# The product h = x U of a low-rank layer: native fp32 in four column groups in place of split halves

**Profiler page.** The page is one execution under the profiler, slowest core; times in us unless marked ns, Lnnn a source line. Parts: engine busy times, 40 slices in busy tenths (PEclk is TensorE's granted clock), DMA queues, the critical chain, the costliest instruction groups (busy, mean ns, idle before and its releaser), DMA issues.

```text
span 332.2 us, 4694 instructions
## 1 busy us (share of the span) xinstructions
PE 305.7 (92%) x1521; PEld 238.8 (72%) x1521; DVE 236.2 (71%) x382; ACT 111.2 (33%) x213; POOL 174.8 (53%) x146
## 2 busy tenths in 40 slices
PE   1869998788999999999999999999999999999990
PEld 1734544656777888888888888888888888888870
DVE  0329400999699978686868686868686878787867
ACT  1636312364042424242424242323232323333200
POOL 4000000859647666666666666565656565656564
PEclk9979999999799999999999999999999999999996
DMA  6999999510513544434443444444444443443033
GB/s 179 389 318 390 387 391 366 187 35 1 212 43 134 175 131 160 141 143 131 152 138 146 132 151 136 144 134 153 135 146 134 149 138 147 131 153 136 0 131 124
DMA packets 30237, 55.84 MB, mean 168 GB/s; under 512 B 2167, under 2 KB 11147, under 8 KB 30227
## 3 DMA queue, kind: packets, MB, share of 16 engines
q1 hardware_dynamic: 29947, 55.67, 49.6%
q10 hardware_dynamic: 280, 0.03, 0.2%
HBM read 38.89 MB, written 16.81 MB: 168 GB/s over the span
## 4 chain that ended last, share of the span: by engine, by line
PE 83%; DMA 8%; DVE 5%; POOL 1%; SPq 1%; ACT 1%; issue 1%; DVEq 0%
PE y_ps L819 17%; PE y_ps L821 16%; PE y_ps L820 16%; PE h_ps L787 8%; DMA dec<-in_L_cond_W_dec_dram 8%; PE xt_ps L769 8%; PE xt_ps L796 4%; PE y_ps L733 3%; PE r_ps L804 2%; PE h_ps L804 2%; PE r_ps L837 1%; PE xt_ps L819 1%; PE xt_ps L821 1%; PE xt_ps L820 1%; DVE u_stat L467 1%; DVE y L641 1%
## 5 line engine op out<-in xcount | busy, mean ns | idle before, releaser
L675 POOL TENSOR_TENSOR y<-y,bias_all 128x512 f32<-128x512 f32 x63 | 81.8, 1300 | 93.2 <-DVE y L490 93.2
L819 PE MATMUL y_ps<-w_hi,xm_hi 128*128 128x512 f32 x236 | 95.3, 404 | 3.1 <-DVE y L490 2.2
L821 PE MATMUL y_ps<-w_hi,xm_lo 128*128 128x512 f32 x236 | 93.7, 397 | 0.0
L820 PE MATMUL y_ps<-w_lo,xm_hi 128*128 128x512 f32 x236 | 93.5, 396 | 0.0
L682 POOL TENSOR_TENSOR x<-x,y 128x512 f32<-128x512 f32 x63 | 82.0, 1303 | 1.1 <-DVE y L496 1.1
L819 PEld LDWEIGHTS y_ps<-w_hi,xm_hi 128*128 128x128 f32 x236 | 44.7, 189 | 14.8 <-DVE y L490 2.6
L310 ACT ACTIVATE xt_hi<-xt_ps 128x512 fp32r<-128x512 f32 x60 | 31.2, 603 | 67.2 <-PE xt_ps L769 67.1
L821 PEld LDWEIGHTS y_ps<-w_hi,xm_lo 128*128 128x128 f32 x236 | 44.6, 189 | 10.8
L820 PEld LDWEIGHTS y_ps<-w_lo,xm_hi 128*128 128x128 f32 x236 | 44.8, 190 | 9.8
L490 DVE TENSOR_TENSOR y<-y_ps,d_all 128x512 f32<-128x512 f32 x59 | 40.3, 683 | 10.3 <-PE y_ps L821 10.3
L326 ACT ACTIVATE xm_hi<-xt_ps,tab 128x512 fp32r<-128x512 f32 x60 | 36.6, 690 | 32.4 <-PE xt_ps L796 32.4
(11 more groups left out here) (132 smaller groups left out, 309.7 us busy)
## 6 DMA issues: line engine op xcount, KB each, us to landing
x_in<-in_x_dram SPq DMA_DIRECT2D x15, 1024.0 KB, 7.7
out_dram<-x SPq DMA_DIRECT2D x15, 1024.0 KB, 5.1
dec<-in_L_cond_W_dec_dram SPq DMA_DIRECT2D x14, 1020.0 KB, 12.6
d_all<-d_dram SPq DMA_DIRECT2D x16, 256.0 KB, 3.1
dec<-in_L_cond_W_dec_dram SPq DMA_DIRECT2D x2, 540.0 KB, 10.1
x_in<-in_L_cond_weight_dram SPq DMA_DIRECT2D x1, 1024.0 KB, 8.4
x<-in_x_dram SPq DMA_DIRECT2D x1, 1024.0 KB, 10.6
out_dram<-x SPq DMA_DIRECT2D x3, 256.0 KB, 2.1
```

The costliest lines, as they stand in the source:

```text
L675: eng.tensor_tensor(y[:, t, :], y[:, t, :], bias_all[:, :], ALU.add).then_inc(biased, 1)
L819: eng.matmul(bank, xm_hi[half][:, c, toks], w_hi[:, c, :], start=c == 0, stop=False)
L820: eng.matmul(bank, xm_hi[half][:, c, toks], w_lo[:, c, :], start=False, stop=False)
L821: last = eng.matmul(bank, xm_lo[half][:, c, toks], w_hi[:, c, :], start=False, stop=c == CT - 1)
```

**Timings so far.**

- measured runs: 335.4, 336.14, 336.19 us, median 336.14 us
- span of the profiled execution: 332.2 us
- PE busy: 305.7 us (92%), weight loads 238.8 us (72%)
- DVE, POOL, ACT busy: 236.2 us (71%), 174.8 us (53%), 111.2 us (33%)
- mean granted TensorE clock: 0.982
- chain that ended last: PE 83%, DMA 8%, DVE 5%
- `product_h` (L787): 8% of that chain

**Computes.**

```python
U = (mu @ W_dec + b_dec).reshape(B, IN_DIM + 1, K)     # layer 1, mu = cond_512
param = jnp.einsum('bik,kj->bij', U, V)
weight, bias = param[:, :-1, :], param[:, -1, :]
x = x + (jnp.einsum('bsd,bde->bse', x, weight) + bias[:, None, :])
...
styles = w @ (affine_w * gain).T + affine_b            # layer 2, w = cond_512
ws = weight[None, :, :] * styles[:, None, :]
dcoefs = jax.lax.rsqrt(jnp.sum(ws * ws, axis=2) + 1e-08)
y = jnp.einsum('blc,oc->blo', x * styles[:, None, :], weight) * dcoefs[:, None, :]
x = x + jnp.clip(y + bias, -CLAMP, CLAMP)
```

**Patch.** The x part is not split any more: ScalarE copies the transposed x into `xt` in plain fp32, and `product_h` multiplies it by U itself (`u_now`), with each quarter of the tokens going to its own column group. So h of token quarter g lands in partitions 32g to 32g+31 of the first 128 columns of the bank. The stack of three groups over 512 tokens is then put together by eight small ScalarE copies (two for each quarter) and four small VectorE subtractions. `v_stat` and the stack are used with 96 rows instead of 128, VectorE's `split_xt` and `u_low` are gone, and `prepare` writes one copy of U instead of three. There are two buffers `xt`, one for each parity.

```diff
-            def split_xt(turn, half, tiles=range(CT), hi=xt_hi):
+            def keep_xt(turn, half, tiles=range(CT)):
...
-                    eng.activation(hi[:, c, :], xt_ps[:, c, :], ACT.Identity).then_inc(xt_hi_done, 1)
+                    eng.activation(xt[half][:, c, :], xt_ps[:, c, :], ACT.Identity).then_inc(xt_kept, 1)
...
# stack_h on ScalarE
-                eng.activation(stack, bank[:, :], ACT.Identity, bias=tab[half][:, U0:U0 + 1])\
-                    .then_inc(h_hi_done, 1)
+                for g in range(4):
+                    quarter, toks = slice(g * GR, (g + 1) * GR), slice(g * P, (g + 1) * P)
+                    for copy in range(2):
+                        last = eng.activation(stack[copy * GR:(copy + 1) * GR, toks], bank[quarter, 0:P], ACT.Identity,
+                                              bias=tab[half][quarter, U0:U0 + 1])
+                    last.then_inc(h_hi_done, 1)
...
# prepare on ScalarE
-                eng.activation(u_stat[half][:, :, 0:3, :],
-                               u_all[:, b, :, :].unsqueeze(2).broadcast_to([P, CT, 3, GR]), ACT.Identity)\
-                    .then_inc(u_hi_done, 1)
-                eng.activation(tab[half][:, :], tab_all[:, b, :], ACT.Identity).then_inc(tab_ready, 1)
+                eng.activation(u_now[half][:, :, :], u_all[:, b, :, :], ACT.Identity)
+                eng.activation(tab[half][:, :], tab_all[:, b, :], ACT.Identity).then_inc(u_ready, 1)
...
# VectorE
-                    eng.tensor_tensor(lo[:, c, :], xt_ps[:, c, :], hi[:, c, :].bitcast(fp32),
-                                      ALU.subtract).then_inc(xt_lo_done, 1)
...
-                eng.scalar_tensor_tensor(stack[lo, :], bank[lo, :], tab[half][lo, U0:U0 + 1],
-                                         stack[lo, :].bitcast(fp32), ALU.add, ALU.subtract)\
-                    .then_inc(h_stacked, 1)
+                for g in range(4):
+                    quarter, toks = slice(g * GR, (g + 1) * GR), slice(g * P, (g + 1) * P)
+                    eng.wait_ge(h_hi_done, 4 * nth + g + 1)
+                    last = eng.scalar_tensor_tensor(stack[2 * GR:3 * GR, toks], bank[quarter, 0:P],
+                                                    tab[half][quarter, U0:U0 + 1], stack[0:GR, toks].bitcast(fp32),
+                                                    ALU.add, ALU.subtract)
+                last.then_inc(h_stacked, 1)
...
-                eng.tensor_tensor(u_stat[half][:, :, 3, :], u_all[:, b, :, :], u_stat[half][:, :, 0, :].bitcast(fp32),
-                                  ALU.subtract).then_inc(u_stat_ready, 1)
...
# product_h on TensorE
-                    u_c = u_stat[half][:, c, :, :].rearrange("p g k -> p (g k)")
-                    for part, parted in enumerate((xt_hi_done, xt_lo_done)):
-
-                        eng.wait_ge(parted, CT * b + c + 1)
-                        last = eng.matmul(bank[:, :], u_c, parts[part][:, c, :], start=c == 0 and part == 0,
-                                          stop=c == CT - 1 and part == 1)
+
+                    eng.wait_ge(xt_kept, CT * b + c + 1)
+                    for g in range(4):
+                        last = eng.matmul(bank[g * GR:(g + 1) * GR, 0:P], u_now[half][:, c, :],
+                                          xt[half][:, c, g * P:(g + 1) * P], start=c == 0, stop=c == CT - 1,
+                                          tile_position=(0, g * GR))
...
# add_rank on TensorE; rank_tile likewise
-                    eng.matmul(xt_ps[:, c, :], v_stat[:, c * P:(c + 1) * P], h_stack[:, :], start=False,
+                    eng.matmul(xt_ps[:, c, :], v_stat[0:RANKS, c * P:(c + 1) * P], h_stack[0:RANKS, :], start=False,
                                stop=True, skip_group_check=True).then_inc(x1_done, 1)
```

More of the change, by code:

```diff
@@ L34, in build @@
     GR = P // 4
+    RANKS = 3 * GR
     CLAMP = 256.0
@@ L76, in build @@
         u_all = sb("u_all", [P, B, CT, GR])
-        u_stat = [sb(f"u_stat{n}", [P, CT, 4, GR], fp32r) for n in range(2)]
+        u_now = [sb(f"u_now{n}", [P, CT, GR]) for n in range(2)]
         v_raw = sb("v_raw", [P, C])
@@ L96, in build @@
         x_in = [sb(f"x_in{n}", [P, TT, C]) for n in range(2)]
-        xt_hi = sb("xt_hi", [P, CT, S], fp32r)
-        xt_lo = sb("xt_lo", [P, CT, S], fp32r)
+        xt = [sb(f"xt{n}", [P, CT, S]) for n in range(2)]
         h_stack = sb("h_stack", [P, S], fp32r)
@@ L111, in build @@
             .rearrange("p (t c) -> p t c", t=NT)
-        early_hi, early_lo = xm_hi[1], xm_lo[1]
         affine_rows = y[:, 0:MT, :].rearrange("p a (t m) -> p (a t) m", m=MU)
@@ L149, in build @@
         u_kept = sem("u_kept")
-        tab_ready = sem("tab_ready")
-        u_hi_done = sem("u_hi_done")
-        u_stat_ready = sem("u_stat_ready")
+        u_ready = sem("u_ready")
         xt_done = sem("xt_done")
-        xt_hi_done = sem("xt_hi_done")
-        xt_lo_done = sem("xt_lo_done")
+        xt_kept = sem("xt_kept")
         h_done = sem("h_done")
@@ L219, in _ @@
                         eng.dma_start(v_raw[g * GR:g * GR + K, :], v_mat).then_inc(v_loaded, 16)
-                    for g in range(3):
+                    for g in range(4):
                         eng.dma_start(bdec_last[g * GR:g * GR + K, :],
@@ L309, in split_xt, with stack_h @@
                     eng.wait_ge(xt_done, CT * b + c + 1)
-                    eng.activation(hi[:, c, :], xt_ps[:, c, :], ACT.Identity).then_inc(xt_hi_done, 1)
-            def stack_h(turn, half, nth=None, stack=h_stack[:, :], bank=h_ps):
+                    eng.activation(xt[half][:, c, :], xt_ps[:, c, :], ACT.Identity).then_inc(xt_kept, 1)
+            def stack_h(turn, half, nth=None, stack=h_stack, bank=h_ps):
                 nth = 2 * turn + half if nth is None else nth
-                eng.wait_ge(tab_ready, nth + 1)
+                eng.wait_ge(u_ready, nth + 1)
                 eng.wait_ge(h_done, nth + 1)
-                eng.activation(stack, bank[:, :], ACT.Identity, bias=tab[half][:, U0:U0 + 1])\
-                    .then_inc(h_hi_done, 1)
+                for g in range(4):
[4 more added lines that the diff above has]
+                    last.then_inc(h_hi_done, 1)
             def split_x1(turn, half, tiles=range(CT)):
@@ L348, in keep_first_y @@
                 eng.activation(y[:, t, :], xt_ps[:, t, :], ACT.Identity).then_inc(first_y_kept, 1)
-            split_xt(0, 0)
+            keep_xt(0, 0)
+            eng.wait_ge(setup_dve, 5)
             for c in range(CT):
-                eng.wait_ge(xt_lo_done, c + 1)
                 eng.activation(xm_hi[0][:, c, :], xt_ps[:, c, :], ACT.Identity,
@@ L379, in _ @@
                 keep_rows(q)
-            split_xt(0, 1, range(2), early_hi)
+            keep_xt(0, 1, range(2))
             eng.wait_ge(u_kept, U_BANKS)
             prepare(0, 1)
-            split_xt(0, 1, range(2, CT), early_hi)
+            keep_xt(0, 1, range(2, CT))
             prepare(0, 0)
@@ L407, in step @@
                     return
-                split_xt(*nxt)
+                keep_xt(*nxt)
                 stack_h(*nxt)
@@ L433, in _ @@
             eng.tensor_tensor(style_sq[:, :, :], s_view, s_view, ALU.mult).then_inc(setup_dve, 1)
[L435 to L439, removed]
-                    eng.tensor_tensor(lo[:, c, :], xt_ps[:, c, :], hi[:, c, :].bitcast(fp32),
-                                      ALU.subtract).then_inc(xt_lo_done, 1)
             def stack_h(turn, half, nth=None, stack=h_stack, bank=h_ps):
                 nth = 2 * turn + half if nth is None else nth
-                lo = slice(2 * GR, 3 * GR)
-                eng.wait_ge(h_hi_done, nth + 1)
-                eng.scalar_tensor_tensor(stack[lo, :], bank[lo, :], tab[half][lo, U0:U0 + 1],
-                                         stack[lo, :].bitcast(fp32), ALU.add, ALU.subtract)\
-                    .then_inc(h_stacked, 1)
+                for g in range(4):
[5 more added lines that the diff above has]
+                last.then_inc(h_stacked, 1)
             def split_x1(turn, half, tiles=range(CT)):
@@ L522, in _ @@
             eng.wait_ge(setup_pe, 10)
-            eng.wait_ge(bdec_last_loaded, 16 * 3)
+            eng.wait_ge(bdec_last_loaded, 16 * 4)
             eng.tensor_scalar(tab_all[:, :, U0:U0 + 1], h_ps[:, 0:B].unsqueeze(2), bdec_last[:, 0:1], None,
@@ L548, in _ @@
                     .broadcast_to([P, ranks, CT, B]), ALU.add).then_inc(u_kept, 1)
[L549 to L554, removed]
             eng.wait_ge(setup_pe, 12)
@@ L589, in _ @@
             scale_y(0, 1, 0, 1)
-            split_xt(1, 0)
             make_x1(0, 1, 2, 1)
             make_x1(0, 1, 3, 1)
-            u_low(1, 0)
             scale_y(0, 1, 1, 1)
@@ L604, in _ @@
             scale_y(0, 1, 3, 1)
-            u_low(1, 1)
             def step(turn, half, seen, last=False):
@@ L613, in step @@
                 scale_y(turn, half, 0, seen)
-                if not last:
-                    split_xt(*nxt)
                 clip(turn, half, 0)
```

(22 more changed lines are left out.)

**Estimate beforehand.** TensorE was taken to bound the kernel from about 100 us on. From 336.1 us, 11 came off for the native h product and 1 for the ramp, with about 1 added for stalls: 325 us, range 321 to 331.

**After the run.** Slower: a run takes 0.82% more time than it did.

The changed kernel takes 338.21 us (median of 11 runs, 336.81 to 339.78) against 335.4 us of the kernel before (median of 11, 334.23 to 337.43): the ratio is 1.0082, 95% interval [1.0058, 1.0105]. It is slower, by 2.8 us between the medians; 325 us, faster, was predicted.

What follows compares the result with a forecast made beforehand.

Steps and rivals of the forecast that it cites:

- the copies' spacing: ScalarE's stack: eight copies of 128 columns following each other 0.23 us apart, 1.9 us for all eight.
- the stall: TensorE at the rank product, due 2.53 us after the stack's start: little or no wait, at most 0.4 us per step.
- The length of one copy: ScalarE's stack: one 128-column copy about 0.33 us, between a 5-column copy of 0.222 us and a 512-column one of 0.689.
- VectorE's last quarter: End of the stack: VectorE's last quarter ends some 0.4 us after ScalarE's copies, 2.3 us after the start.
- The native product: TensorE's h product: 1.07 us instead of 1.86, saving 0.79 us per step, about 11 us over 14 steps.
- the strongest way to a slower end: h product: no overlap across column groups, 3.7 us per step, time near 361 us; slower by over 0.3% given 0.06.
- The ramp: Setup near 65 us, where VectorE's splits hold up TensorE: 1 us expected back.
- VectorE off the path: Steady-state steps: VectorE loses xt_lo, which is not on the path there.
- The sum: Whole kernel: 336.1 - 11 - 1, and about 1 for stalls, is 325 us.

**Why the prediction was wrong.**

- **The main cause.** The change makes the kernel slower because the stack of h, formerly one ScalarE copy of 0.69 us, became eight small copies that take 3.01 us one after the other, with VectorE's last subtraction 0.36 us more. The rank product that needs the stack comes one main tile after h, and TensorE now waits for it: 0.75 us longer than before, and 0.13 us more for the four rank products after the wait, 0.88 us in each step. This eats the 0.65 us that the new product saves and 0.2 us more; the step went from 16.65 to 16.85 us. With the rank product moved 1.4 us later in the changed kernel, and nothing else, the step fell to 15.98 us and the kernel from 338.2 to 329.1 us; with one copy per quarter of the tokens instead of two, which halves ScalarE's part and leaves VectorE's as it is, the step fell to 15.99 us and the time to 325.3 us.

- **The step that failed: the copies' spacing, and with it the stall.** The prediction took 0.23 us from one copy to the next, 1.9 us for eight, the stack ready 2.3 us after ScalarE's start, and so at most 0.4 us of wait per step; its sum had 1 us for stalls in all. Measured were 3.40 us from ScalarE's start to the end of the last subtraction, where an unhindered rank product, 0.23 us behind the start of main tile 2's last product, would have come after 2.69 us, and a loss of 0.88 us per step, 11.4 us over 13 steps. The length of one copy, about 0.33 us by its estimate, was near the measured 0.361 us, and so was the 0.4 us for VectorE's last quarter (0.39 us). But the spacing had about 0.10 us of overlap in it, which the rows that it named do not show: they give lengths only. ScalarE's large copies do overlap so (four of 128x512 in 2.07 us, 0.60 us each, start 0.49 us apart). These small ones don't: eight in 3.01 us are (3.01 - 0.36) / 7 = 0.38 us apart, more than the length of one. The trace of before already had copies of 128 columns that would have given a nearer figure, four of 128x128 from one bank that take 1.14 us, 0.26 us apart; eight at that spacing would have taken 2.2 us, still short of 3.0.

- **Where the spacing comes from.** Every one of the eight changes partitions against the one ahead of it, in what it reads or in what it writes. When the copies were written to the partitions that they were read from, the two of a pair started 0.27 us apart instead of 0.37, and the eight took 2.52 us. The Trainium skill, "ScalarE: Activation LUTs", section "What ACT_TABLE_LOAD costs", states that "Back-to-back ACTIVATEs overlap by ≈ 93 ns". The traces agree for copies on the same partitions (0.36 us long, 0.27 us apart), and differ where the partitions change (0.36 us long, 0.38 us apart on average); the measurement decides.

- **The native product: right, a little too large.** Predicted was a saving of 0.79 us in each of 14 steps, 11 us; 0.65 us was measured, and 13 steps have this order, 8.5 us. The four column groups do run side by side: the 32 records of a step take 1.08 us, and the first four take 0.32 us together, where one alone is 0.27 to 0.30 us long. Sixteen products of 0.23 us one after the other, the strongest way to a slower end that the prediction named, would take 3.7 us. The Trainium skill, "TensorE: Matmul & The Clock Gate", section "Part 3: Packing small matmuls — row/col tiling", says that small products which a tile position puts into different parts of the array run concurrently, and the trace agrees. The slower end came by another way, the wait, which the prediction held to be at most half of what it is.

- **The ramp: gained, and lost again to the stack.** One microsecond was to come back in the setup from VectorE's missing splits. From the last W_dec products to the first product of h it took 65.00 - 56.06 = 8.94 us before, and 64.41 - 57.24 = 7.17 us in the run with the rank product moved later, whose setup is the same as the changed kernel's. But the setup has three stacks, each of 3.0 us instead of 0.7, and TensorE waits 2.63 us for the first of them. So up to the transposes of the first of the 13 steps it took 98.10 - 56.06 = 42.04 us before and 42.09 us in that run: no net gain. With one copy per quarter this stretch took 39.50 us. In the profile of the changed kernel it took 43.78 us, and that execution had a low granted clock twice: 0.50 from 60 to 62.5 us, and 0.54 from 75 to 80 us. The second stretch came after the wait for the first stack; 512-column products started 0.43 us apart in it instead of 0.23 us (the lower of the clock's two levels, 1.2 GHz). The run with the rank product moved later has it too (0.56 from 70 to 75 us, 0.76 from 75 to 80 us); the kernel before and the run with one copy per quarter show 1.00 from 60 to 80 us.

- **VectorE off the path: right.** Its busy time fell from 236.2 to 214.3 us; in the steps the missing splits could win nothing, since TensorE had no idle time at the product of h before.

- **The sum.** 11 us less was forecast and 2.8 us more was measured, 13.8 us apart. The stalls make about 10.4 us of this (11.4 instead of 1), the native product 2.5 us (8.5 instead of 11), and the ramp 1 us.

**What to carry to other kernels.**

When an array is fed a smaller product, follow its result through all that gathers it: pieces that were one instruction and are now eight are priced by their spacing, not by their columns, and the spacing is read from a row of the same kind, here copies that move between partitions. Compare that chain with the work that the bottleneck engine has to do in the meantime (here 2.7 us left of a main tile when ScalarE starts, against 3.4 us of gathering); if it is longer, a later place of the consumer in the order is a small edit to try: 1.4 us later turned +0.8% into -1.7%, though the last step lost 1.4 us by it.

**What the runs showed of the hardware.**

Small ScalarE copies (32 partitions x 128 columns, PSUM to SBUF, with a bias column) followed each other by 0.27 us on the same partitions and by 0.37 to 0.39 us when either side moved to another group of 32 partitions. In the run with one copy per quarter only the side read from moved, and four took 1.52 us, (1.52 - 0.36) / 3 = 0.39 us apart; in the changed kernel, within a pair, only the side written to moved, and the two took 0.73 us, 0.37 us apart. The timeline of the changed kernel's setup has the other kind, on all 128 partitions, from one bank:

```profile
36.65 1.14 ACT L366 ACTIVATE vt_hi<-r_ps,tab_all 128x128 fp32r<-128x128 f32 x4 [1.84 <-PE r_ps L827]
```

Four take 1.14 us, (1.14 - 0.36) / 3 = 0.26 us apart if one is as long as the small ones. What in the engine makes the move between partitions cost the overlap was not tried.

The 32 weight loads of 128x32 in a step run within 0.81 us, while products run. The first four records of the native product take 0.32 us together:

```profile
206.93 0.32 PE L756 MATMUL h_ps<-xt,u_now 128*32 128x128 f32 x4
```

So short native products of 128 columns in four column groups ran at about the rate of long ones: 1.08 us for 2,048 columns with the start and end in it, against 1.84 us for 4,080 columns in the setup. Going into this form and out of it cost 0.2 us: the first of its products started 0.33 us after the product ahead of it, and the first full-array product behind it took 0.34 us until the next start, both 0.23 us otherwise.
